# First attention of a two-block network: context from bare exponentials, sums by products with the head mask, inverse sums on ScalarE, context normalised

## The chip, the cores and the metric

The kernel runs on one core of one Trainium2 chip. The metric is the time of one execution on the device in microseconds, as the median of several runs. A core has five engines with queues of their own, which meet only at semaphores: TensorE (PE, with its weight loads PEld), VectorE (DVE), ScalarE (ACT), GpSimd (POOL) and SyncE (SP), which issues all transfers of this kernel.

## What is computed

The network is two blocks of four stages each, with residuals, on an input of 32 sequences of 32 tokens of 128 features. The change lies in the second stage, the first block's attention. Its reference, cut to what matters here:

```python
b, s, e = x.shape                     # 32, 32, 128
h, d, w = (HEADS, HEAD_DIM, WIN)      # 16, 8, 32
q = _rope_headaxis(q) / jnp.sqrt(jnp.float32(d))
k = _rope_headaxis(k)
...
scores = jnp.einsum('bcxhd,bcyhd->bhcxy', qc, k3)
...
probs = jax.nn.softmax(scores, axis=-1)
ctx = jnp.einsum('bhcxy,bcyhd->bcxhd', probs, v3).reshape(b, s, e)
return ctx @ Wo.T + bo
```

With 32 tokens there is one window, so each head of each sequence attends over its own 32 tokens. Before it a language adapter and a normalisation are computed; behind it come a linear layer by category and a mixture of low-rank experts, and in the second block experts, eight attention layers, experts again, and routed trees.

## The kernel before

All tokens stay on the chip. They are split into two halves of 16 sequences (`h`, 512 tokens each). Each half has scratch slots `z(h, k)` of 128x512 and four PSUM banks `ps[h][:, 0..3]` of 512 columns. The engines' programs are written out by hand in one block for each engine; the order of an engine's instructions is the order of its Python code, and a wait holds everything behind it on that engine.

The first attention runs in 2 NG = 8 steps `n`, with half `h = n % 2` and group `g = n // 2` of GB = 4 sequences. TensorE takes in turn, for n: the value product (L1533, four products into bank 2, after GpSimd has repeated the tokens, `b_rep`, and after ScalarE has emptied the bank two steps ago, `b_vx`), the scores (L1543, banks 3 or 0), and the context of step n - 2 (`context`, L1546 to L1558: 16 products of a 128x32 weight with 32 columns, placed at the four column positions of the array, into the columns of bank 1 that belong to the group). Two more turns at the end take the last two contexts, with eight filler products (`keep_warm`) ahead of each. ScalarE takes for n four scaled copies of the value product into one slot for each head of a quadrant (L689), and the exponential of the scores (L693). VectorE takes for n `scores`: the maximum over the keys (L1030) and the subtraction (L1031); and one step behind, `probabilities`: sum (L1037), reciprocal (L1038), multiplication (L1039) and the 32x32 block transpose (L1040) that TensorE needs for the context. `own.link` is a wait of VectorE on its own last result.

When both halves are through, ScalarE adds the value bias to each half's context in PSUM (L696, `linear`, shown in the trace under its helper's line L653), TensorE applies the output weights (L1571), VectorE adds the residual, TensorE turns the result (helper `turn`, L1458) for the category product (L1585, 128x32 weights with 128 columns, placed at the four column positions), and so on. GpSimd waits for the last context (`b_ctx`) before it clears scratch for the mixture and rounds the mixture's weights (L597 to L602); the mixture's first product is L1597.

The eight later layers use three semaphores `f_q`, `f_k`, `f_v` for the projections of each half, which TensorE computes in the order query, key, value. ScalarE's `feature_maps` loads a table of functions by hand (L783, logarithm and exponential) and `ratio` does so again (L800, the other table).

Of the kernel before, what the change touches and what calls it, by code (L numbers as in the profile page):

```python
# [11 lines left out]
ALU = mybir.AluOpType  # L12
ACT = mybir.ActivationFunctionType
AX_X = mybir.AxisListType.X

P = 128
B, S, D = 32, 32, 128
# [10 lines left out]
QUAD = 32  # L28
HPQ = QUAD // HD
HG = HEADS // HPQ  # L30
GB = 4
NG = HB // GB
# [26 lines left out]
R_L0Q, R_L0K, R_L0V = LCH, LCH + 1, LCH + 2  # L59
# [120 lines left out]
def network(nc, I, konst, out):  # L180
    ctx = ExitStack()
    with ctx:
# [113 lines left out]
        class Sems(dict):  # L296
# [4 lines left out]
        S_ = Sems()  # L301
# [1 line left out]
            dve k_mem p_mm p_mmc p_hot  # L303
            p_gw
            x_tr x_f a_hid a_relu a_mask a_out a_tr a_cond var rstd xn xn_late
            b_qk b_k b_rep b_qe b_vr b_vx b_sc b_sub b_exp b_pt b_ctx b_ctxc b_out b_res b_tr c_act
            c_pe c_out d_r1 d_z d_e d_zt d_ztc d_zl d_hid d_relu d_r2 d_out d_res d_tr d_xf
            e_xl e_w e_hid e_hi e_lo e_acc e_accc e_accd e_gx e_p1 e_p1c e_p2 e_p2c e_sum e_g1 e_g1c e_g2 e_gw e_gl e_ge e_out
            f_q f_k f_v f_ke f_qe f_ln f_qd f_den f_ratio f_u f_o f_og f_tr f_x f_y f_ft f_w1 f_h f_w2 f_w2g
            g_res g_tr g_xf  # L310
            g_xl g_w g_hid g_hi g_lo g_acc g_accc g_accd g_gx g_p1 g_p1c g_p2 g_p2c g_sum g_g1 g_g1c g_g2 g_gw g_gl g_ge g_out
            ld_n h_w h_xl h_sc h_dec h_cnt h_stc h_lb h_lbc h_hid h_relu h_mask h_hi h_lo h_acc h_accc h_s h_sub h_exp h_pt h_o h_fin"""
# [13 lines left out]
        def z(h, n, k=1):  # L326
            return Z[h][:, n, :] if k == 1 else Z[h][:, n:n + k, :]
# [15 lines left out]
        def spread(ap, n):  # L343

            return ap.unsqueeze(len(ap.shape)).to_broadcast([*ap.shape, n])
# [187 lines left out]
        def _(pool):  # L533
# [58 lines left out]
                        pool.wait_ge(S_[k + "_acc"], order.net(f - 3, 1))  # L592
                    split(arena[:, f].rearrange("p a n -> p (a n)"), lambda part: w_part(f, part), k + "_w")

            pool.wait_ge(S_["b_ctx"], 2)
            for h in HALVES:
                own.link(nc.gpsimd.memset(zg[h], 0.0))  # L597
                nc.gpsimd.memset(zg[h][:, :, 0:3, MER:MER + 1], 1.0).then_inc(S_["p_pool"], 1)
# [49 lines left out]
        def _(act):  # L648
# [3 lines left out]
            def linear(dst, src, bias, scale=1.0):  # L652
                return nc.scalar.activation(dst, src, ACT.Identity, bias=bias, scale=scale)  # L653
# [24 lines left out]
            for h in HALVES:  # L678
                act.wait_ge(S_["b_qk"], h + 1)
                for q in range(HG):  # L680
                    ins = linear(keys_by_quadrant(h)[:, :, q, :], by_batch(ps[h][:, 1, :]), key_bias[:, q:q + 1],
                                 vmask[:, q * HD:q * HD + 1])
                ins.then_inc(S_["b_k"], 1)
            for n in range(2 * NG):
                h, g = n % 2, n // 2

                act.wait_ge(S_["b_vr"], n + 1)
                for j in range(HPQ):
                    ins = nc.scalar.activation(by_head(z(h, 12 + g), j), by_head(ps[h][:, 2, :], j), ACT.Copy,  # L689
                                               scale=vmask[:, j * HD:j * HD + 1])  # L690
                ins.then_inc(S_["b_vx"], 1)
                act.wait_ge(S_["b_sub"], n + 1)
                nc.scalar.activation(z(h, 4 + g), z(h, 4 + g), ACT.Exp).then_inc(S_["b_exp"], 1)  # L693
            for h in HALVES:
                act.wait_ge(S_["b_ctx"], h + 1)
                linear(z(h, 0), ps[h][:, 1, :], cols0[:, R_L0V:R_L0V + 1]).then_inc(S_["b_ctxc"], 1)  # L696
            for h in HALVES:
                act.wait_ge(S_["b_tr"], h + 1)
                copy(xf[:, h], ps[h][:, 3, :], "c_act")
# [81 lines left out]
            def feature_maps(l, h, s):  # L781

                nc.scalar.preload_act_table_set("natural_log_exp_and_others")  # L783
                def keys():
                    act.wait_ge(S_["f_k"], l * 2 + (h + 1))
                    nc.scalar.activation(z(h, 9), ps[h][:, 2, :], ACT.Relu, bias=col(V_BK, s))
                    nc.scalar.activation(z(h, 6), ps[h][:, 2, :], ACT.Exp, bias=col(V_BK, s)).then_inc(S_["f_ke"], 1)

                act.wait_ge(S_["f_q"], l * 2 + (h + 1))
                nc.scalar.activation(z(h, 4), ps[h][:, 0, :], ACT.Exp, bias=col(V_BQ, s)).then_inc(S_["f_qe"], 1)  # L790
                keys()

# [119 lines left out]
        def _(dve):  # L912
# [110 lines left out]
            def grouped(ap, n=S):  # L1023
                return ap.rearrange("p (a s) -> p a s", s=n)
# [6 lines left out]
                V.tensor_tensor(grouped(z(h, 4 + g)), grouped(sc), spread(small[:, h, 0:16], S), ALU.subtract  # L1031
                                ).then_inc(S_["b_sub"], 1)

            def probabilities(n):
                h, g = n % 2, n // 2
                dve.wait_ge(S_["b_exp"], n + 1)
                own.link(V.tensor_reduce(small[:, h, 16:32], grouped(z(h, 4 + g)), AX_X, ALU.add))  # L1037
                own.link(V.reciprocal(small[:, h, 32:48], small[:, h, 16:32]))  # L1038
                own.link(V.tensor_tensor(grouped(z(h, 4 + g)), grouped(z(h, 4 + g)), spread(small[:, h, 32:48], S), ALU.mult))  # L1039
                V.transpose(z(h, 8 + g), z(h, 4 + g)).then_inc(S_["b_pt"], 1)  # L1040

            for n in range(2 * NG + 1):
                if n < 2 * NG:
                    scores(n)
                if n >= 1:
                    probabilities(n - 1)

            def residual(h, src, old, new, sem):
                V.tensor_tensor(new[:, h].rearrange("p i d -> p (i d)"), src, old[:, h].rearrange("p i d -> p (i d)"),
# [232 lines left out]
            def products(l, h, s):  # L1282


                ksum, kv = small[:, h, 0:HB], small[:, h, HB:2 * HB]
                dve.wait_ge(S_["f_v"], l * 2 + (h + 1))
                done = own.mark(V.scalar_tensor_tensor(z(h, 9), ps[h][:, 1, :], col(V_BV, s), z(h, 8), ALU.add, ALU.mult))
                own.step(V.reciprocal(small2[:, h, HB:2 * HB], ksum))
                own.after(done)
                return own.mark(V.tensor_reduce(kv, by_batch(z(h, 9)), AX_X, ALU.add, negate=True))  # L1290
# [161 lines left out]
        def _(pe):  # L1452
# [8 lines left out]
            def keep_warm(n, bank):  # L1461


                for _ in range(n):
                    T.matmul(bank, filler[:, :].to_broadcast([P, P]), filler[:, :].to_broadcast([P, HT]), start=True, stop=True)  # L1465
# [80 lines left out]
            def context(n):  # L1546
                h, g = n % 2, n // 2
                pe.wait_ge(S_["b_pt"], n + 1)
                pe.wait_ge(S_["b_vx"], n + 1)
                for b in range(GB):  # L1550
                    for q in range(HG):
                        r = slice(q * QUAD, (q + 1) * QUAD)
                        at = (b * HG + q) * S
                        col = (g * GB + b) * S
                        ins = T.matmul(ps[h][r, 1, col:col + S], z(h, 12 + g)[:, b * D + q * QUAD:b * D + (q + 1) * QUAD],
                                       z(h, 8 + g)[:, at:at + S], start=True, stop=True, tile_position=(0, q * QUAD))
                if g == NG - 1:
                    ins.then_inc(S_["b_ctx"], 1)  # L1558

            for n in range(2 * NG + 2):  # L1560
                if n < 2 * NG:
                    scores(n)
                if n >= 2:
                    if n >= 2 * NG:
                        keep_warm(8, ps[0][:, 0, :])
                    context(n - 2)
            for h in HALVES:
                pe.wait_ge(S_["b_ctxc"], h + 1)
# [198 lines left out]
            def project(l, h, s, n):  # L1767

                T.matmul(ps[h][:, (0, 2, 1)[n], :], wl[s][:, n * D:(n + 1) * D], cf[:, h], start=True, stop=True  # L1769
                         ).then_inc(S_[("f_q", "f_k", "f_v")[n]], 1)  # L1770

            def bias_rows(h, bank, n, s, tiles=range(TILES)):

# [275 lines left out]
```

## Time and profile before

| | |
|---|---|
| median of the runs | 622.82 us (622.18 to 623.61, 3 runs) |
| the profiled execution | 621.99 us, of which the span from the first to the last instruction is 620.1 us |
| TensorE busy | 581.6 us (94% of the span) |
| VectorE busy | 428.3 us (69%) |
| ScalarE busy | 336.7 us (54%) |
| GpSimd busy | 127.2 us (21%) |
| chain that ended last | TensorE 61%, VectorE 26%, issue 6%, ScalarE 5% |

Line numbers (L1543) are those of the kernel before; an operation that a helper records has the helper's line. The chain that ended last is followed back from the last instruction: at each step to what released it, or to the instruction before it on its engine. A timeline row gives the start, the length, the engine, the line, the operation with its operands, and how often it was repeated in one piece; a bracket at its end gives the time that the engine stood idle before it, and what ended the wait. A float32 product appears as two instructions. The ends of matmuls are modelled, and neighbouring activations overlap a little. The granted clock of TensorE is given as a share of full speed; its two levels are 1.2 and 2.4 GHz.

### The profile page before, as it was taken

Reading aid. Unit: us, or ns where it says so; the run is one execution under the profiler, and the core shown is the slowest. Engines: PE = TensorE matmul, PEld = TensorE weight load, DVE = VectorE, ACT = ScalarE, POOL = GpSimd, SP = SyncE. Lnnn points to the kernel's source line nnn. Section 1 sums busy time; section 2 is a strip of 40 time slices with the busy share of each in tenths; the row PEclk is TensorE's granted clock in tenths of the full one; section 3 lists DMA queues with packets and bytes.
Section 4 is the critical chain, followed back from the end, with each engine's and each line's share of the span. In section 5 each row is a group of like instructions: output and inputs, shape, how many; then the busy total and the mean of one; then the engine's idle time right before and its main releaser. Section 6 shows DMA issues by size and latency. Waiting matters only on the chain.

```text
span 620.1 us, 9580 instructions
## 1 busy us (share of the span) xinstructions
PE 581.6 (94%) x3303; PEld 409.0 (66%) x3303; DVE 428.3 (69%) x1029; ACT 336.7 (54%) x556; POOL 127.2 (21%) x116
## 2 busy tenths in 40 slices
PE   9676899999989999989999999999998999999997
PEld 4565677888864555647465655657476888577787
DVE  4899535577487668575867768575847566898954
ACT  4074334344436656576667566576654344498742
POOL 0320240242200021213213041211210664000000
PEclk9989999999999999999999999999999999999999
DMA  4123903550005001010101001010000000000001
GB/s 110 54 60 63 264 4 102 121 104 1 1 0 170 1 2 52 1 52 2 51 0 36 15 0 51 0 51 0 2 2 0 1 0 1 0 2 0 2 1 35
DMA packets 43995, 21.90 MB, mean 35 GB/s; under 512 B 14704, under 2 KB 41067, under 8 KB 43958
## 3 DMA queue, kind: packets, MB, share of 16 engines
q1 hardware_dynamic: 43958, 21.42, 12.9%
q8 instruction: 21, 0.34, 0.2%
q14 instruction: 16, 0.13, 0.1%
HBM read 20.82 MB, written 0.52 MB: 34 GB/s over the span
## 4 chain that ended last, share of the span: by engine, by line
PE 61%; DVE 26%; issue 6%; ACT 5%; DVEq 0%; POOL 0%; POOLq 0%
PE ps L1822 9%; PE ps L1714 9%; PE ps L1732 9%; PE ps L1816 6%; PE ps L1953 5%; PE ps L1979 4%; PE ps L1986 2%; PE ps L1791 2%; DVE small L1264 2%; DVE z L1260 2%; DVE z L1269 2%; DVE zr L1201 2%; PE ps L1465 1%; PE ps L1628 1%; PE ps L1458 1%
## 5 line engine op out<-in xcount | busy, mean ns | idle before, releaser
L748 ACT ACTIVATE zr<-ps 128x512 fp32r<-128x512 f32 x96 | 57.5, 599 | 76.4 <-PE ps L1714 72.8
L1201 DVE SCALAR_TENSOR_TENSOR zr<-ps,zr 128x512 fp32r<-128x512 f32 x96 | 64.7, 690 | 46.6 <-ACT zr L748 46.1
L545 POOL TENSOR_TENSOR rstd<-mv,minus_half 128x4 f32<-128x4 f32 x34 | 38.0, 1118 | 203.3 <-DVE mv L954 203.3
L1822 PEld LDWEIGHTS ps<-wl,z 128*128 128x128 f32 x512 | 64.1, 192 | 17.5 <-issue 9.6
L1822 PE MATMUL ps<-wl,z 128*128 128x128 f32 x512 | 68.4, 276 | 0.0
L1816 PE MATMUL ps<-cf,wl 128*128 128x512 f32 x128 | 63.2, 606 | 1.0
L1465 PE MATMUL ps<-filler 128*128 128x512 bf16 x236 | 61.4, 393 | 0.9 <-POOL filler L534 0.9
L817 ACT ACTIVATE z<-ps,vl 128x512 f32<-128x512 f32 x64 | 43.1, 687 | 25.7 <-PE ps L1816 25.6
L1732 PE MATMUL ps<-zr 128*128 128x512 f32 x144 | 46.1, 401 | 4.8 <-DVE zr L1201 4.7
L1714 PE MATMUL ps<-zr 128*128 128x512 f32 x144 | 45.1, 394 | 1.5 <-DVE zr L1129 1.5
L653 ACT ACTIVATE cf<-ps,vl 128x512 f32<-128x512 f32 x32 | 24.9, 778 | 35.0 <-PE ps L1802 34.9
L1769 PE MATMUL ps<-cf,wl 128*128 128x512 f32 x96 | 43.8, 593 | 0.0
L1432 DVE SCALAR_TENSOR_TENSOR z<-z,kc 128x512 f32<-128x512 f32 x48 | 35.5, 749 | 10.6 <-ACT z L889 9.4
L889 ACT ACTIVATE z<-ps,cols 128x512 f32<-128x512 f32 x48 | 32.9, 686 | 16.9 <-PE ps L1953 16.8
L941 DVE TENSOR_TENSOR yt<-ps,z 128x512 f32<-128x512 f32 x16 | 11.1, 691 | 44.2 <-ACT z L822 44.2
L1465 PEld LDWEIGHTS ps<-filler 128*128 128x128 bf16 x236 | 22.9, 101 | 26.2 <-issue 8.1
L1732 PE MATMUL ps<-zr,arena_r 128*128 128x512 f32 x96 | 37.5, 391 | 0.0
L1714 PE MATMUL ps<-zr,arena_r 128*128 128x512 f32 x96 | 37.5, 390 | 0.0
L1732 PEld LDWEIGHTS ps<-zr 128*128 128x128 f32 x144 | 25.8, 188 | 13.1 <-DVE zr L1201 8.6
L1816 PEld LDWEIGHTS ps<-cf,wl 128*128 128x128 f32 x128 | 21.2, 190 | 16.1 <-issue 11.5
L1714 PEld LDWEIGHTS ps<-zr 128*128 128x128 f32 x144 | 26.4, 188 | 8.1 <-issue 3.0
L1314 DVE TENSOR_TENSOR yt<-ps,z 128x256 f32<-128x256 f32 x32 | 13.3, 416 | 22.6 <-ACT z L805 22.6
(271 smaller groups left out, 1184.4 us busy)
## 6 DMA issues: line engine op xcount, KB each, us to landing
wl<-in_L_attn_W SPq DMA_DIRECT2D x16, 256.0 KB
big<-in_L_cond_weight SPq DMA_DIRECT2D x32, 64.0 KB, 1.7
arena<-in_L_cond_expert_wi SPq DMA_DIRECT2D x1, 1024.0 KB, 6.4
arena<-in_L_cond_expert_wo SPq DMA_DIRECT2D x4, 256.0 KB, 7.5
big<-in_L_ffn_q_w SPq DMA_DIRECT2D x2, 512.0 KB, 5.1
big<-in_L_ffn_k_w SPq DMA_DIRECT2D x2, 512.0 KB, 7.2
tree_v<-in_L_ffn_v_w SPq DMA_DIRECT2D x2, 512.0 KB, 7.1
arena<-in_L_cond_share_wi SPq DMA_DIRECT2D x1, 768.0 KB, 7.6
```

Of the source, the lines that this page charges most:

```text
L545: nc.gpsimd.tensor_tensor(rstd[:, half, :], mv[:, half, :, 1], minus_half[:, :], ALU.pow).then_inc(S_["rstd"], 1)
L748: nc.scalar.activation(hidden_part(h, n, 0), ps[h][:, n % 2, :], ACT.Relu).then_inc(S_[k + "_hi"], 1)
L817: nc.scalar.activation(z(h, c), ps[h][:, FFN_BANK[c], :], ACT.Gelu_apprx_tanh, bias=col(V_FF + c, s)).then_inc(S_["f_h"], 1)
L889: nc.scalar.activation(z(h, 4 + n % 3), ps[h][:, n % 2, :], ACT.Relu, bias=cols[:, R_LEAF + n:R_LEAF + n + 1]).then_inc(S_["h_relu"], 1)
L1201: V.scalar_tensor_tensor(hidden_part(h, n, 1), ps[h][:, n % 2, :], 0.0, hidden_part(h, n, 0), ALU.max, ALU.subtract).then_inc(S_[k + "_lo" ...
L1432: V.scalar_tensor_tensor(z(h, 8 + n % 3), z(h, 12 + t), kc[:, K_LEAF + c:K_LEAF + c + 1], z(h, 4 + n % 3), ALU.is_equal, ALU.mult).then_in ...
L1465: T.matmul(bank, filler[:, :].to_broadcast([P, P]), filler[:, :].to_broadcast([P, HT]), start=True, stop=True)
L1714: ins = T.matmul(ps[h][:, n % 2, :], w_part(f, a)[:, c * P:(c + 1) * P], x_part(h, b), start=(m == 0), stop=(m == 2))
L1732: ins = T.matmul(ps[h][:, 2 + f % 2, :], w_part(f, a)[:, FF + c * P:FF + (c + 1) * P], hidden_part(h, n, b), start=(c == 0 and m == 0), st ...
L1769: T.matmul(ps[h][:, (0, 2, 1)[n], :], wl[s][:, n * D:(n + 1) * D], cf[:, h], start=True, stop=True).then_inc(S_[("f_q", "f_k", "f_v")[n]], 1)
L1816: T.matmul(ps[h][:, FFN_BANK[c], :], wl[s][:, 4 * D + c * P:4 * D + (c + 1) * P], cf[:, h], start=True, stop=True).then_inc(S_["f_w1"], 1)
L1822: ins = T.matmul(ps[h][:, 2, tok(h, i)], z(h, c)[:, tok(h, i)], wl[s][:, 4 * D + FF + c * D:4 * D + FF + (c + 1) * D], start=False, stop=( ...
```

## The change

VectorE no longer sums and divides the exponentials: it only transposes them (`weights_turned`), and TensorE forms the context from the bare exponentials. Each context is followed on TensorE by four products with a 128x32 part of the head mask `vmask` as weights, which give the sums in the rows of the context, beside it in the same PSUM bank (columns 128 to 255). ScalarE takes the logarithm of the sums and the exponential of its negative (`inverse_sums`), two steps behind, with a table of functions for both loaded by hand ahead of the loop. VectorE multiplies the context by the result (`normalised_context`, three steps behind) into the slot `z(h, 3)`, from which ScalarE adds the bias. All groups use the same columns of the bank, so a context waits for the multiplication of the group before. The fillers ahead of each of the last two contexts are three instead of eight. The three projection semaphores of the later layers become one, `f_qkv`, counted in the order of the products.

```diff
@@ -303,10 +303,10 @@
             dve k_mem p_mm p_mmc p_hot
             p_gw
             x_tr x_f a_hid a_relu a_mask a_out a_tr a_cond var rstd xn xn_late
-            b_qk b_k b_rep b_qe b_vr b_vx b_sc b_sub b_exp b_pt b_ctx b_ctxc b_out b_res b_tr c_act
+            b_qk b_k b_rep b_qe b_vr b_vx b_sc b_sub b_exp b_pt b_ctx b_root b_mul b_ctxc b_out b_res b_tr c_act
             c_pe c_out d_r1 d_z d_e d_zt d_ztc d_zl d_hid d_relu d_r2 d_out d_res d_tr d_xf
             e_xl e_w e_hid e_hi e_lo e_acc e_accc e_accd e_gx e_p1 e_p1c e_p2 e_p2c e_sum e_g1 e_g1c e_g2 e_gw e_gl e_ge e_out
-            f_q f_k f_v f_ke f_qe f_ln f_qd f_den f_ratio f_u f_o f_og f_tr f_x f_y f_ft f_w1 f_h f_w2 f_w2g
+            f_qkv f_ke f_qe f_ln f_qd f_den f_ratio f_u f_o f_og f_tr f_x f_y f_ft f_w1 f_h f_w2 f_w2g
             g_res g_tr g_xf
             g_xl g_w g_hid g_hi g_lo g_acc g_accc g_accd g_gx g_p1 g_p1c g_p2 g_p2c g_sum g_g1 g_g1c g_g2 g_gw g_gl g_ge g_out
             ld_n h_w h_xl h_sc h_dec h_cnt h_stc h_lb h_lbc h_hid h_relu h_mask h_hi h_lo h_acc h_accc h_s h_sub h_exp h_pt h_o h_fin"""
@@ -592,7 +592,7 @@
                         pool.wait_ge(S_[k + "_acc"], order.net(f - 3, 1))
                     split(arena[:, f].rearrange("p a n -> p (a n)"), lambda part: w_part(f, part), k + "_w")
 
-            pool.wait_ge(S_["b_ctx"], 2)
+            pool.wait_ge(S_["b_ctx"], 2 * NG)
             for h in HALVES:
                 own.link(nc.gpsimd.memset(zg[h], 0.0))
                 nc.gpsimd.memset(zg[h][:, :, 0:3, MER:MER + 1], 1.0).then_inc(S_["p_pool"], 1)
@@ -681,6 +681,16 @@
                     ins = linear(keys_by_quadrant(h)[:, :, q, :], by_batch(ps[h][:, 1, :]), key_bias[:, q:q + 1],
                                  vmask[:, q * HD:q * HD + 1])
                 ins.then_inc(S_["b_k"], 1)
+            nc.scalar.preload_act_table_set("natural_log_exp_and_others")
+
+            def inverse_sums(n):
+                h, g = n % 2, n // 2
+                inv = z(h, 4 + g)[:, 0:GB * S]
+                act.wait_ge(S_["b_ctx"], n + 1)
+                nc.scalar.activation(inv, ps[h][:, 1, GB * S:2 * GB * S], ACT.Ln).then_inc(S_["b_root"], 1)
+                act.wait_ge(S_["b_root"], 2 * n + 1)
+                nc.scalar.activation(inv, inv, ACT.Exp, scale=-1.0).then_inc(S_["b_root"], 1)
+
             for n in range(2 * NG):
                 h, g = n % 2, n // 2
 
@@ -691,9 +701,12 @@
                 ins.then_inc(S_["b_vx"], 1)
                 act.wait_ge(S_["b_sub"], n + 1)
                 nc.scalar.activation(z(h, 4 + g), z(h, 4 + g), ACT.Exp).then_inc(S_["b_exp"], 1)
-            for h in HALVES:
-                act.wait_ge(S_["b_ctx"], h + 1)
-                linear(z(h, 0), ps[h][:, 1, :], cols0[:, R_L0V:R_L0V + 1]).then_inc(S_["b_ctxc"], 1)
+                if n >= 2:
+                    inverse_sums(n - 2)
+            for h in HALVES:
+                inverse_sums(2 * NG - 2 + h)
+                act.wait_ge(S_["b_mul"], 2 * NG - 1 + h)
+                linear(z(h, 0), z(h, 3), cols0[:, R_L0V:R_L0V + 1]).then_inc(S_["b_ctxc"], 1)
             for h in HALVES:
                 act.wait_ge(S_["b_tr"], h + 1)
                 copy(xf[:, h], ps[h][:, 3, :], "c_act")
@@ -782,11 +795,11 @@
 
                 nc.scalar.preload_act_table_set("natural_log_exp_and_others")
                 def keys():
-                    act.wait_ge(S_["f_k"], l * 2 + (h + 1))
+                    act.wait_ge(S_["f_qkv"], l * 6 + (3 * h + 2))
                     nc.scalar.activation(z(h, 9), ps[h][:, 2, :], ACT.Relu, bias=col(V_BK, s))
                     nc.scalar.activation(z(h, 6), ps[h][:, 2, :], ACT.Exp, bias=col(V_BK, s)).then_inc(S_["f_ke"], 1)
 
-                act.wait_ge(S_["f_q"], l * 2 + (h + 1))
+                act.wait_ge(S_["f_qkv"], l * 6 + (3 * h + 1))
                 nc.scalar.activation(z(h, 4), ps[h][:, 0, :], ACT.Exp, bias=col(V_BQ, s)).then_inc(S_["f_qe"], 1)
                 keys()
 
@@ -1031,19 +1044,24 @@
                 V.tensor_tensor(grouped(z(h, 4 + g)), grouped(sc), spread(small[:, h, 0:16], S), ALU.subtract
                                 ).then_inc(S_["b_sub"], 1)
 
-            def probabilities(n):
+            def weights_turned(n):
                 h, g = n % 2, n // 2
                 dve.wait_ge(S_["b_exp"], n + 1)
-                own.link(V.tensor_reduce(small[:, h, 16:32], grouped(z(h, 4 + g)), AX_X, ALU.add))
-                own.link(V.reciprocal(small[:, h, 32:48], small[:, h, 16:32]))
-                own.link(V.tensor_tensor(grouped(z(h, 4 + g)), grouped(z(h, 4 + g)), spread(small[:, h, 32:48], S), ALU.mult))
                 V.transpose(z(h, 8 + g), z(h, 4 + g)).then_inc(S_["b_pt"], 1)
 
-            for n in range(2 * NG + 1):
+            def normalised_context(n):
+                h, g = n % 2, n // 2
+                dve.wait_ge(S_["b_root"], 2 * n + 2)
+                V.tensor_tensor(z(h, 3)[:, g * GB * S:(g + 1) * GB * S], ps[h][:, 1, 0:GB * S], z(h, 4 + g)[:, 0:GB * S],
+                                ALU.mult).then_inc(S_["b_mul"], 1)
+
+            for n in range(2 * NG + 3):
                 if n < 2 * NG:
                     scores(n)
-                if n >= 1:
-                    probabilities(n - 1)
+                if 1 <= n < 2 * NG + 1:
+                    weights_turned(n - 1)
+                if n >= 3:
+                    normalised_context(n - 3)
 
             def residual(h, src, old, new, sem):
                 V.tensor_tensor(new[:, h].rearrange("p i d -> p (i d)"), src, old[:, h].rearrange("p i d -> p (i d)"),
@@ -1283,7 +1301,7 @@
 
 
                 ksum, kv = small[:, h, 0:HB], small[:, h, HB:2 * HB]
-                dve.wait_ge(S_["f_v"], l * 2 + (h + 1))
+                dve.wait_ge(S_["f_qkv"], l * 6 + (3 * h + 3))
                 done = own.mark(V.scalar_tensor_tensor(z(h, 9), ps[h][:, 1, :], col(V_BV, s), z(h, 8), ALU.add, ALU.mult))
                 own.step(V.reciprocal(small2[:, h, HB:2 * HB], ksum))
                 own.after(done)
@@ -1547,22 +1565,28 @@
                 h, g = n % 2, n // 2
                 pe.wait_ge(S_["b_pt"], n + 1)
                 pe.wait_ge(S_["b_vx"], n + 1)
+                if n >= 2:
+                    pe.wait_ge(S_["b_mul"], n - 1)
                 for b in range(GB):
                     for q in range(HG):
                         r = slice(q * QUAD, (q + 1) * QUAD)
                         at = (b * HG + q) * S
-                        col = (g * GB + b) * S
-                        ins = T.matmul(ps[h][r, 1, col:col + S], z(h, 12 + g)[:, b * D + q * QUAD:b * D + (q + 1) * QUAD],
-                                       z(h, 8 + g)[:, at:at + S], start=True, stop=True, tile_position=(0, q * QUAD))
-                if g == NG - 1:
-                    ins.then_inc(S_["b_ctx"], 1)
+                        T.matmul(ps[h][r, 1, b * S:(b + 1) * S], z(h, 12 + g)[:, b * D + q * QUAD:b * D + (q + 1) * QUAD],
+                                 z(h, 8 + g)[:, at:at + S], start=True, stop=True, tile_position=(0, q * QUAD))
+
+                for q in range(HG):
+                    r = slice(q * QUAD, (q + 1) * QUAD)
+                    ins = T.matmul(ps[h][r, 1, GB * S:2 * GB * S].rearrange("p (b s) -> p b s", b=GB), vmask[:, 0:QUAD],
+                                   z(h, 8 + g).rearrange("p (b q s) -> p b q s", b=GB, q=HG)[:, :, q, :],
+                                   start=True, stop=True, tile_position=(0, q * QUAD))
+                ins.then_inc(S_["b_ctx"], 1)
 
             for n in range(2 * NG + 2):
                 if n < 2 * NG:
                     scores(n)
                 if n >= 2:
                     if n >= 2 * NG:
-                        keep_warm(8, ps[0][:, 0, :])
+                        keep_warm(3, ps[0][:, 0, :])
                     context(n - 2)
             for h in HALVES:
                 pe.wait_ge(S_["b_ctxc"], h + 1)
@@ -1767,7 +1791,7 @@
             def project(l, h, s, n):
 
                 T.matmul(ps[h][:, (0, 2, 1)[n], :], wl[s][:, n * D:(n + 1) * D], cf[:, h], start=True, stop=True
-                         ).then_inc(S_[("f_q", "f_k", "f_v")[n]], 1)
+                         ).then_inc(S_["f_qkv"], 1)
 
             def bias_rows(h, bank, n, s, tiles=range(TILES)):
```

## Rows read from the trace of the kernel before

**Rows 1.** Chain that ended last, 29 to 80 us: start us, length us, what.

```profile
42.75 1.65 PE ps L1533 x8
44.40 1.72 PE ps L1543 x8
...
53.57 0.59 DVE small L1030
...
54.18 0.69 DVE z L1031
54.87 0.60 DVE small L1037
...
55.50 0.26 DVE small L1038
...
55.79 0.70 DVE z L1039
...
56.51 0.71 DVE z L1040
57.22 0.59 DVE small L1030
...
65.04 1.85 PE ps L1465 x8
...
67.37 1.98 PE ps L1571 x16
...
71.66 1.99 PE ps L1585 x64
...
75.07 1.94 PE ps L1597 x16
```

**Rows 2.** Timeline of one step of the loop, TensorE and ScalarE.

```profile
53.62 0.46 PE L1555 MATMUL ps<-z 128*32 128x32 f32 x32 [1.22 <-DVE z L1040]
...
54.01 1.16 PE L1533 MATMUL ps<-w_att,z 128*128 128x128 f32 x8
...
54.91 0.63 ACT L693 ACTIVATE z<-z 128x512 f32<-128x512 f32 x1 [1.99 <-DVE z L1031]
55.01 1.06 PE L1543 MATMUL ps<-z 128*128 128x128 f32 x8
...
55.44 1.13 ACT L689 ACTIVATE z<-ps,kc 128x128 f32<-128x128 f32 x4
```

**Rows 3.** Windows: length, each engine's busy us (instructions), granted clock, DMA share, GB/s.

```profile
42.30:46.00 3.70, 3.70 (x48) 3.47 (x48) 3.45 (x6) 1.77 (x5) 0.00 (x0) 0.61 0.24 64
...
54.00:58.00 4.00, 2.79 (x62) 2.54 (x52) 3.83 (x8) 1.66 (x5) 0.00 (x0) 1.00 0.27 37
```

**Rows 4.** Timeline at the start of the loop, 36 to 43 us.

```profile
36.77 1.18 ACT L689 ACTIVATE z<-ps,kc 128x128 f32<-128x128 f32 x4
...
38.27 1.06 PE L1533 MATMUL ps<-w_att,z 128*128 128x128 f32 x8
...
42.29 0.46 PE L1555 MATMUL ps<-z 128*32 128x32 f32 x32 [2.08 <-DVE z L1040]
```

**Rows 5.** Groups by line and shape (busy us, mean ns), and ScalarE's timeline about a load.

```profile
L1164 DVE TENSOR_TENSOR gexp<-ps,gsm 128x128 f32<-128x128 f32 x1 | 0.3, 291 | 0.0
...
L753 ACT ACTIVATE gh<-ps 128x128 f32<-128x128 f32 x4 | 0.9, 275 | 2.2 <-PE ps L1672 2.2
...
300.61 1.28 ACT L800 ACT_TABLE_LOAD   x1
301.91 0.78 ACT L653 ACTIVATE cf<-ps,vl 128x512 f32<-128x512 f32 x1
```

**Rows 6.** Timeline at the end of the loop: TensorE, ScalarE, GpSimd.

```profile
66.91 0.46 PE L1555 MATMUL ps<-z 128*32 128x32 f32 x32
...
67.45 0.69 ACT L653 ACTIVATE z<-ps,cols 128x512 f32<-128x512 f32 x1 [1.64 <-PE ps L1555]
...
68.73 0.72 POOL L600 CAST lora_r<-lora_all 96x640 fp32r<-96x640 f32 x1
```

## What was predicted before the run

> **What bounds the kernel now.** The busy shares of the whole span are no guide, because the edit touches one stage, so I went first to the chain of waits, cut to the stretch from 29 to 80 us, and looked for the first attention's loop in it. From 46 us to the last context the chain lies on VectorE alone [rows 1]. One step n (one half h and one group g of four sequences; eight steps) is six VectorE instructions in a row: maximum, subtraction, sum, reciprocal, multiplication, transpose, 0.59 + 0.69 + 0.60 + 0.26 + 0.70 + 0.71 = 3.55 us with gaps of some 0.02 us, and the next step begins 57.22 - 53.57 = 3.65 us later. The timeline of that step says how far the other engines are from it [rows 2]: TensorE waits 1.22 us for the transpose before each context, ScalarE waits 1.99 us for each subtraction. TensorE's own work per step is 0.39 (context, start to the start of the value product) + 1.00 (to the scores) + 1.06 = 2.45 us. ScalarE's own work is 0.53 us (exponential, to the start of the next copy) and some 1.03 us (four scaled copies). So the stage is bound by VectorE with 1.2 us of room on TensorE, and after it the chain goes to TensorE (output product, turns, categories) with nothing beside it that could hide or swallow a shift.
>
> One step is out of pattern: in step 3 value product and scores took 1.65 + 1.72 = 3.37 us [rows 1] where a usual step has 2.06 [rows 2]. The granted clock says why: 0.61 of full between 42.3 and 46 us, so part of it at 1.2 GHz, against 1.00 between 54 and 58 [rows 3]; just before, TensorE had stood still for 2.08 us [rows 4]. That is 1.3 us on the present path.
>
> **What the change takes away.** Sum, reciprocal and multiplication leave VectorE: 0.60 + 0.26 + 0.70 = 1.56 us and three gaps a step. In their place comes one multiplication of 128x128 from PSUM, 0.29 us by the nearest row [rows 5]. VectorE's step becomes 0.65 + 0.69 + 0.71 + 0.29 + gaps = 2.45 us.
>
> **What it adds on TensorE.** Four products a step of 128 columns onto 32 output partitions each, in the four column positions in turn. The trace has the very form: the category product (64 instructions for 32 such products) takes 1.99 us, 31 ns an instruction [rows 1], so four products, eight instructions, take 0.25 us. The other end is the price of products that don't share the array: eight instructions of 128 columns at 1.06 us [rows 2]. I take 0.25, as shape and positions are those of the category product; the upper end is a rival below. TensorE's step becomes 2.45 + 0.25 = 2.70 us. That is the new bound of the loop, 0.25 above VectorE's.
>
> **What it adds on ScalarE.** A logarithm and an exponential of 128x128 a step; the row for a 128x128 activation from PSUM is 0.275 us [rows 5], so about 0.31 + 0.20 with the hop between them, and ScalarE's step is 0.53 + 1.03 + 0.51 = 2.07 us. It is in order, so I checked who stands behind its new wait. Measured from the end of the scores of step m: subtraction done at 1.44, exponential from 1.47, logarithm of step m-2 from 2.00. The sums that it waits for were finished 0.6 us after those scores, so the wait is over before it is reached. Behind it are the copies of step m+1, which start at 2.5 and are asked for by TensorE only two steps later. The multiplication of step m-3 on VectorE comes at 2.2 to 2.5, its inverse was ready a step earlier, and the new wait of TensorE (the context of step m-1 needs that product, since PSUM columns are used again) is met at 2.5, where TensorE arrives at 2.7. The room there is 0.2 us, the smallest of the loop.
>
> **The table load.** A load now stands ahead of the loop on ScalarE, between the masked keys and the first copy. The row: 1.28 us, and the next activation starts 0.02 us behind it [rows 5]; activations overlap by 0.1 us, a load does not, so the first copy, now at 36.77 [rows 4], starts at 38.2 and ends at 39.4. Nothing hides it: TensorE's value product of step 2 waits for that copy and moves from 38.27 [rows 4] to 39.4. Its scores end at 39.4 + 2.06 = 41.46. In return the idle of 2.08 us that preceded the low clock is gone, since the context of step 0 (its exponential ends at 39.8, its transpose at 40.6) finds its operand ready when TensorE comes to it. I take the clock as full from there. The Trainium skill says something else of the load: "ScalarE: Activation LUTs", section "What ACT_TABLE_LOAD costs", adds a drain of about 1.38 us to the 1.28, and by it my sum would be 617.3; the row of the next activation [rows 5] speaks against it.
>
> **The sum.** Scores of step 7 end at 41.46 + 5 x 2.70 = 54.96 us. Then the tail, from that moment: transpose of step 6 done at 2.17, product of step 4 at 2.49, so context 6 starts at 57.5 and with its sums ends at 58.14. Three fillers instead of eight, 3/8 of 1.85 us [rows 1], bring TensorE to 58.84; transpose 7 (58.2) and product 5 (58.5) are done, context 7 and sums end at 59.48. ScalarE inverts step 6 from 58.2, VectorE multiplies until 59.1, ScalarE's biased copy of half 0 runs from 59.15 to 59.85; logarithm and exponential of step 7 until 60.35, product until 60.7, copy of half 1 until 61.4 (0.69 us as now [rows 6]). The tail is thus longer than now, where the copy follows context 7 (66.91 [rows 6]) at once. The last half of the output product, 0.99 of 1.98 us [rows 1], ends at 62.4, where it now ends at 67.37 + 1.98 = 69.35. Gain 6.9 us.
>
> **Behind the stage.** All that follows on the chain moves by the same 6.9 us unless a load arrives late. GpSimd's memsets wait for the last context as now. It went on to the mixture's weights at 68.73 without a wait [rows 6], so they had landed by then; TensorE needs them at 75.07 [rows 1], in future at 68.2, which bounds the loss there at 0.5 us, and I take none. The merged projection semaphore counts the same products in the same order: zero, with nothing that could cover or uncover it.
>
> From the profiled execution's 621.99 us that makes 615.1; the median of the runs shown, 622.82, lies 0.83 above, so the median forecast is **615.9 us**.
>
> **The rivals.**
> *The ring through ScalarE and VectorE binds.* If hops and waits add 0.4 us more than I count, the product of step m-3 is late for the context and a step takes 3.1: 5 x 0.4 = 2.0, so 617.9 us. For it speaks the room of 0.2 us; against it that all other rooms are over 0.5. Chance 0.12.
> *The table load costs as much again.* The first copy comes another 1.3 us late and all behind it: 617.2 us. The skill's page named above has this rule. Against it: the activation right behind a load [rows 5]. Chance 0.04.
> *The sums don't share the array*, so that the change doesn't relieve the loop but gives its time to TensorE: 1.06 - 0.25 = 0.81 us more in five steps and for both last contexts, 7 x 0.81 = 5.7, so 621.6 us, about no change. Against it stands the category product. Chance 0.05.
> *Slower: the clock stays at its lower level through the loop.* With five fillers fewer twice, and a pause of a microsecond at its start, TensorE may be granted 1.2 GHz where it is now the bound. A step then takes 3.37 [rows 1] for 2.06, and context with sums some 1.0 for 0.64: 1.7 us more, five steps 8.5, output product some 1.3: 625.7 us. It decides from the fourth of five such steps, 4 x 1.7 = 6.8. Against it: at 54 to 58 us TensorE was busy 2.79 of 4 us at full clock [rows 3], and will be busier. Chance 0.03. That the clock falls for one step, as now, costs 1.3 and belongs to the forecast's own range.
>
> **How the numbers follow.** Forecast 0.76 at 615.9. Its range: a step no shorter than VectorE's 2.45 gives 5 x 0.25 = 1.25 less, no load loss, some 0.8 us between runs: 613.8. Above: one step at the low clock 1.3, the ScalarE ring 2.0 or the load 1.3, not all at once: 619.0. That takes in the first two rivals and leaves out the last two and a little of the rest. A measurement of this kernel can tell 0.2%, 1.25 us, from no change. Faster: 0.76 + 0.12 + 0.04 = 0.92; same: 0.05; slower: 0.03.
>
> **What would show it.** In the profile of the changed kernel: VectorE no longer on the chain through the loop but TensorE's value product, scores and context; 2.70 us from one value product to the next; eight instructions of the new sums line in about 0.25 us; a load of 1.28 us and the first copy near 38.2; granted clock near 1.00 from 42 us; the output product ending near 62.4; everything behind it shifted alike. A step of 3.1 us with TensorE waiting for the new multiplication, sums of 1 us, or a clock of 0.6 through the loop would each prove me wrong.

## The result and the profile after

| | before | after |
|---|---|---|
| median | 622.19 us (622.07 to 623.61, 5 runs) | 616.83 us (616.68 to 618.92, 5 runs) |
| profiled execution, span | 621.99, 620.1 us | 617.32, 615.5 us |
| TensorE busy | 581.6 us (94%) | 581.7 us (95%) |
| VectorE busy | 428.3 us (69%) | 418.5 us (68%) |
| ScalarE busy | 336.7 us (54%) | 341.7 us (56%) |

The ratio is 0.9912 with a 95% interval of 0.9897 to 0.9927: 5.4 us faster by the medians, 4.7 us in the profiled executions. Forecast were 6.9.

The chain of waits of the changed kernel, in order of time as in [rows 1], shows the load, the loop and its tail:

```profile
38.05 1.28 ACT L684
...
39.34 1.15 ACT z L699 x4
...
40.63 1.13 PE ps L1551 x8
...
48.57 1.09 PE ps L1551 x8
49.66 0.89 PE ps L1561 x8
50.55 0.39 PE ps L1574 x32
50.94 0.26 PE ps L1579 x8
51.20 1.09 PE ps L1551 x8
...
54.92 0.91 PE ps L1561 x8
...
57.89 0.19 DVE z L1055
...
58.21 0.43 PE ps L1574 x26
...
59.94 0.72 ACT z L653
...
61.52 0.73 ACT z L653
...
62.29 1.16 PE ps L1595 x8
```

VectorE has left the loop's chain. A step is value product (L1551), scores (L1561), context (L1574) and sums (L1579), 51.20 - 48.57 = 2.63 us, and the eight instructions of the sums take 0.26 us. The scores of step 7 end at 55.83 and the output product at 62.29 + 1.16 = 63.45, where it ended at 69.35 before [rows 1]. The timeline of one step shows how little room VectorE and ScalarE have left (a bracket is the idle time before an instruction):

```profile
49.41 0.63 ACT L703 ACTIVATE z<-z 128x512 f32<-128x512 f32 x1 [0.47 <-DVE z L1044]
...
49.91 0.25 DVE L1055 TENSOR_TENSOR z<-ps,z 128x128 f32<-128x128 f32 x1
...
50.23 0.31 ACT L692 ACTIVATE z<-z 128x128 f32<-128x128 f32 x1
...
50.59 0.69 DVE L1043 TENSOR_REDUCE small<-ps 128x16 f32<-128x512 f32 x1 [0.42 <-PE ps L1561]
```

In this step VectorE waits 0.42 us for TensorE, and ScalarE 0.47 for VectorE. Four windows of the same execution, with the granted clock as the third number from the end, as in [rows 3]:

```profile
28.00:31.00 3.00, 2.25 (x6) 0.89 (x4) 0.69 (x1) 0.00 (x0) 0.00 (x0) 0.50 0.20 57
...
30.00:33.00 3.00, 1.49 (x4) 0.73 (x3) 2.68 (x5) 1.12 (x2) 1.24 (x3) 0.50 0.17 48
33.00:36.00 3.00, 3.00 (x12) 1.73 (x12) 2.46 (x5) 2.41 (x5) 1.60 (x3) 0.71 0.23 63
...
49.00:51.00 2.00, 2.00 (x54) 1.81 (x53) 1.57 (x4) 1.56 (x6) 0.00 (x0) 1.00 0.16 47
```

The loop has its full clock. But from 28 us until some time before 36, ahead of all that was changed, TensorE was at 1.2 GHz. VectorE's key bias, the last step ahead of the keys, starts at 31.62 and not at 31.19, ScalarE then waits 0.59 us between the keys of the two halves for TensorE, and so the first copy starts at 39.34 and not at 38.2. That was not so in the kernel before.

Further down the two executions do not run in parallel either. The lead of the changed kernel is 5.9 us at the end of the output product, 6.2 in the layers 1 to 4, and 4.6 at the end. Of that 1.6 us go in two later layers, which no edit touched. In the timeline of the changed kernel, at one place of each later layer, GpSimd's subtraction of the mean (L613) meets VectorE's clamp of the queries (L1287):

```profile
323.81 1.04 POOL L613 TENSOR_TENSOR yt<-yt,mv 128x512 f32<-128x512 f32 x1 [6.86 <-DVE mv L967]
323.82 1.32 DVE L1287 TENSOR_SCALAR z<-z 128x512 f32<-128x512 f32 x1
...
428.55 0.43 DVE L1287 TENSOR_SCALAR z<-z 128x512 f32<-128x512 f32 x1
...
428.67 1.21 POOL L613 TENSOR_TENSOR yt<-yt,mv 128x512 f32<-128x512 f32 x1 [6.86 <-DVE mv L967]
```

and in the kernel before, in the layer that answers to the first pair (there the clamp is L1269):

```profile
330.07 1.33 POOL L613 TENSOR_TENSOR yt<-yt,mv 128x512 f32<-128x512 f32 x1 [6.87 <-DVE mv L954]
330.08 0.43 DVE L1269 TENSOR_SCALAR z<-z 128x512 f32<-128x512 f32 x1
```

In the first six of these seven layers the two start within 0.03 us of each other, and one of them loses (in the last, the second pair above, the clamp is 0.12 us ahead): either VectorE's clamp takes 1.3 us for 0.43, or GpSimd's subtraction 1.33 for 1.04. When the clamp loses, the chain is 0.83 us longer. It lost in 4 of 7 layers of the kernel before and in 6 of 7 of the changed one.

### The profile page after: what moved, and what is told of

Same layout as the page of the kernel before. It is cut to its first block, busy times and chain, and to the rows that moved or that the text cites. A ratio compares the mean times of both kernels' runs of the same rounds, so it can differ in the third digit from the quotient of the medians.

```text
span 615.5 us, 9725 instructions
## 1 busy us (share of the span) xinstructions
PE 581.7 (95%) x3357; PEld 408.4 (66%) x3357; DVE 418.5 (68%) x1013; ACT 341.7 (56%) x573; POOL 125.7 (20%) x116
## 4 chain that ended last, share of the span: by engine, by line
PE 63%; DVE 23%; ACT 6%; issue 6%; SPq 1%; DMA 0%; DVEq 0%; POOL 0%
PE ps L1846 10%; PE ps L1738 9%; PE ps L1756 9%; PE ps L1840 6%; PE ps L1977 5%; PE ps L2003 4%; PE ps L2010 2%; DVE z L1287 2%; PE ps L1815 2%; DVE small L1282 2%; DVE z L1278 2%; DVE zr L1219 2%; PE ps L1652 1%; PE ps L1476 1%; DVE xn L983 1%
## 5 line engine op out<-in xcount | busy, mean ns | idle before, releaser
L1483 PE MATMUL ps<-filler 128*128 128x512 bf16 x226 | 58.5, 390 | 0.9 <-POOL filler L534 0.9
L1826 PE MATMUL ps<-kc,xn 128*128 128x128 f32 x128 | 22.8, 288 | 7.4 <-POOL xn L620 5.2
```

## The experiments

My theory was that the stage itself gave what was forecast (TensorE's step with the shared sums as the new bound, a bare load, a longer tail), and that the clock ahead of the loop and the race in the layers took the rest. The rivals: that the ring through ScalarE and VectorE binds the loop, that the load is hidden or dearer, and that the rest is drift. Times below are medians; each is beside runs of the kernel before on the same chip (622.3 to 622.8 us).

**The race in the layers, taken from both kernels.** GpSimd's subtraction waits until VectorE's queries are formed:

```diff
                     pool.wait_ge(S_["var"], norm_count(l - 1, 1, 1) + 2)
+                    pool.wait_ge(S_["f_qd"], l * 2 + 1)
                     own.step(nc.gpsimd.tensor_tensor(yt[:, 1], ...
```

> The changed kernel, and in each later layer GpSimd's subtraction of the mean (second half) waits until VectorE has formed the queries of the first half (f_qd). Theory A (a race in the later layers decides part of the time): in the profile of the changed kernel VectorE's clamp of the queries took 1.31 us in 6 of 7 layers, where it began 0.01 us behind that subtraction, and 0.43 us in the other; each such loss is 0.83 us on the chain. With the order fixed all seven take 0.43 us and the time falls by 6 x 0.83 = 5.0 us to about 612. Theory B (the difference further down is only drift between executions): no change, 616 to 618; or slower by up to 1 us, as GpSimd's part of the layer starts 1.2 us later.

> The kernel before with the same wait. Theory A: 4 of 7 layers lost the race in its profile, so the time falls by 4 x 0.83 = 3.3 us to about 619, and the difference between this and the changed kernel with the wait is the first attention's alone, without the luck of the race: 7 us where the changed kernel meets no low clock ahead of the loop, 5.9 where it does. Theory B: no change, 622 to 623.

Measured: 615.41 us (613.97 to 615.64), ratio 0.9874 [0.9858, 0.9890], and 620.86 us (620.19 to 623.22), ratio 0.9973 [0.9963, 0.9984]. All runs of one line of the kernel together (count; shortest, median and longest in ns), first the clamp of the changed kernel, then clamp and subtraction with the order:

```profile
L1287 DVE TENSOR_SCALAR z<-z x16: 420/424/1317, 184.7 to 438.8; 128x512 f32<-128x512 f32 x16
```

```profile
L1288 DVE TENSOR_SCALAR z<-z x16: 419/424/429, 186.2 to 436.9; 128x512 f32<-128x512 f32 x16
...
L614 POOL TENSOR_TENSOR yt<-yt,mv x7: 1353/1354/1359, 221.8 to 427.8; 128x512 f32<-128x512 f32 x7
```

No clamp loses any more, the race is real, and from layer 1 on the two ordered profiles keep the same distance to 0.02 us. The gain by the medians is 1.4 and 1.8 us, not 5.0 and 3.3, for two reasons. The subtraction now always takes 1.35 us and starts later: a whole layer, from one clamp of the first half to the next, takes 34.35 us with the order, where the won race gave 34.14 and the lost one 34.96. So the order saves 0.61 us on a lost race and costs 0.21 on a won one. From the clamp of layer 1 to that of layer 7 the changed kernel took 428.55 - 218.96 = 209.59 us and takes 426.42 - 220.43 = 205.99, 3.6 us less; the kernel before gains 2.0 in the same way. The difference of the two, 1.6 us, is what the race took from the change. The other reason is the clock: after_order's profile has it at 0.52 from 40 to 43 us, just behind the pause of TensorE at the load, and at 0.66 from 180 to 185, and so it reaches layer 0 1.46 us later than the changed kernel's profile.

**The clock, held up in both kernels.** Fillers in the pauses, on top of the order:

```diff
-                if h == 0:
-                    keep_warm(4, ps[1][:, 1, :])
+                keep_warm((13, 5)[h], ps[1][:, 1, :])
...
             for n in range(2 * NG + 2):
+                if n == 2:
+                    keep_warm(4, ps[0][:, 0, :])
```

In the kernel before the last two lines stand instead ahead of `context(0)`, with seven fillers.

> The changed kernel with the order of the run after_order and with filler products in three pauses of TensorE: 13 instead of 4 ahead of the first half's keys, 5 ahead of the second half's, 4 ahead of the value product of step 2, where TensorE waits for the copy behind the table load. Theory A (the clock falls in one of these pauses in every execution, at a place that varies, and costs 0.6 to 1.3 us): granted clock near 1.00 from 25 to 50 us, scores of step 7 ending 1.0 us earlier than in after_order's profile when measured from the start, executions closer together, time 614.3 us against 615.4. Theory B (the clock falls for another reason, or fillers don't count): a stretch of 3 us near 0.5 remains, no change or slower by up to 0.5 us.

> The kernel before with the order of before_order and fillers in its pauses: 13 and 5 at the same two places, and 7 ahead of the context of step 0. Theory A: clock near 1.00, the 1.3 us of slow value product and scores in step 3 gone, 619.7 us against 620.9; the difference to after_warm is then the first attention's own. It would be 29.3 us of eight VectorE steps of 3.65 against the changed loop: some 5.5 to 6 us, since with a full clock the kernel before gains 1.3 and the changed one 1.0. Theory B: no change.

Measured: 613.23 us (612.72 to 613.83), ratio 0.9854 [0.9839, 0.9869], and 619.53 us (619.35 to 620.18), ratio 0.9956 [0.9942, 0.9969]. Both show a clock of 1.00 from 25 to 60 us. This pair is the change with the clock held up around the loop and without the race: 6.3 us by the medians, 6.6 between the profiled executions (619.79 and 613.15). By the chains, from VectorE's key bias, which the edit doesn't touch, to the end of the output product, first before_warm:

```profile
31.24 0.22 DVE key_bias L1013
...
67.06 1.98 PE ps L1573 x16
```

and after_warm:

```profile
30.56 0.23 DVE key_bias L1026
...
36.30 1.28 ACT L685
...
60.55 1.16 PE ps L1597 x8
```

The stage took 69.04 - 31.24 = 37.80 us and takes 61.71 - 30.56 = 31.15: 6.65 us. That the profiled executions differ by nearly the same is in part chance. after_warm reaches the key bias 0.68 us earlier, which no edit explains, and loses 0.87 us between the output product and layer 0, where its clock fell once more:

```profile
175.00:180.00 5.00, 2.70 (x8) 2.02 (x9) 4.04 (x7) 0.93 (x2) 0.00 (x0) 0.81 0.00 0
180.00:185.00 5.00, 4.87 (x16) 2.52 (x15) 3.18 (x6) 3.25 (x5) 0.00 (x0) 0.85 0.26 67
```

In the kernel before, with its low clock, the stage took 69.35 - 31.19 = 38.16 us, from this row on:

```profile
31.19 0.22 DVE key_bias L1012
```

So the slow step 3 cost 0.36 us, and not the 1.3 that TensorE lost in it: the chain of waits ran through TensorE there, yet VectorE, at work on the step before, would have been free only 0.3 us earlier.

**The table load moved ahead of the keys**, and no fillers ahead of step 2, as their pause goes:

```diff
+            nc.scalar.preload_act_table_set("natural_log_exp_and_others")
             act.wait_ge(S_["p_hot"], 5)
             for h in HALVES:
                 act.wait_ge(S_["b_qk"], h + 1)
...
-            nc.scalar.preload_act_table_set("natural_log_exp_and_others")
```

> after_warm with the table load of the first attention moved ahead of the masked keys, where ScalarE idles for over ten microseconds, and without the four fillers ahead of step 2, whose pause it removes. Theory A (the load of 1.28 us is bare, as forecast): the first copy starts as the keys end, the value product of step 2 comes 1.2 us earlier, and since VectorE's transpose of step 0 then binds, the end of the output product comes 0.9 us earlier; 612.3 us against 613.2. Theory B (something else holds step 2, so the load was hidden): no change. Theory C (a switch costs a drain of as much again): 2.2 us gained, or the same loss in the new place.

Measured: 611.86 us (611.40 to 612.95), ratio 0.9830 [0.9816, 0.9845]. Its chain:

```profile
31.03 0.22 DVE key_bias L1025
...
39.73 0.63 DVE z L1050
40.40 0.46 PE ps L1573 x32
...
60.11 1.16 PE ps L1594 x8
```

From key bias to the end of the output product 61.27 - 31.03 = 30.24 us, 0.91 less than after_warm: the load was bare, the gain is as expected, and what now holds the first context back is VectorE's transpose of step 0. The medians differ by 1.4 us. Between the profiled executions, 1.29 us apart, 0.71 us more lie between the output product and layer 0, where the clock fell in after_warm (175 to 185 us) and not here, and 0.47 go off again, as this one reaches the key bias that much later. This version is the fastest of all here.

**The sums computed twice.**

```diff
-                for q in range(HG):
+                for q in [*range(HG), *range(HG)]:
                     r = slice(q * QUAD, (q + 1) * QUAD)
                     ins = T.matmul(ps[h][r, 1, GB * S:2 * GB * S]...
```

> after_warm with the four products for the sums done twice in each step (same operands, same place, same results). Theory A (TensorE bounds the loop, and the four column positions share the array): a step grows from 2.63 by 0.22 to 0.26, the end of the output product comes 8 x 0.25 = 1.9 us later, 615.1 us. Theory B (the ring through ScalarE and VectorE bounds it): the second set hides, step 2.63, at most 0.5 us later at the end. If the products did not share the array, a step would grow by 1 us.

Measured: 615.35 us (615.10 to 615.53), ratio 0.9885 [0.9870, 0.9900]; 2.1 us above after_warm. The chain of one step:

```profile
45.15 1.09 PE ps L1551 x8
...
47.13 0.39 PE ps L1574 x32
47.52 0.48 PE ps L1579 x16
48.00 1.09 PE ps L1551 x8
```

The second set costs 0.22 us, and the step grows by the same 0.22, to 2.85. So TensorE binds the loop and nothing hides there. Four products in the four column positions cost 0.22 to 0.26 us, where the eight instructions of full products took 1.06 [rows 2]. The ring through ScalarE and VectorE is out.

**The fillers of the tail.** Eight again, on after_warm (`keep_warm(3, ...)` becomes `keep_warm(8, ...)`), and none, on after_hoist (`keep_warm(0, ...)`):

> after_warm with eight fillers again ahead of each of the last two contexts. Theory A: the first five more hide in the wait for the transpose but for 0.1 us, the second five delay the last context, and with it the sums, by 1.1 us: 614.4 us against 613.2; so the shorter fillers are part of the gain. Theory B (the last context waits for the multiplication two steps before anyway): no change. With the clock at full in the tail of after_warm, more fillers have nothing to give back.

> after_hoist without any filler ahead of the last two contexts. Theory A (the fillers hold the last context back by 0.65 us, and the clock doesn't need them): the last context follows the one before at once, the end of the output product 0.6 us earlier, 611.2 us against 611.9, clock 1.00 in the tail. Theory B (the clock falls in the longer pauses): clock near 0.5 for some 3 us after the loop, and 0.5 to 1.5 us slower than after_hoist.

Eight: 614.88 us (614.31 to 615.48), ratio 0.9877 [0.9862, 0.9893], 1.65 us above after_warm; 1.10 of it in the stage, which takes 63.42 - 31.17 = 32.25 us. The last context stands behind the second eight:

```profile
57.96 1.85 PE ps L1484 x8
59.81 0.39 PE ps L1574 x32
```

None: ratio 0.9843 [0.9821, 0.9866], no better than after_hoist, and not of a piece. Executions of 611.43, 611.54 and 613.02 us stand beside two of 615.65 and 615.93 (the profiled one is the first of these two; one of 1461.29 us is left out of the ratio). Windows of the profiled one:

```profile
55.00:58.00 3.00, 1.46 (x80) 1.10 (x80) 2.25 (x6) 1.79 (x6) 0.00 (x0) 0.89 0.24 23
58.00:61.00 3.00, 2.34 (x17) 2.05 (x10) 0.44 (x2) 1.92 (x4) 1.21 (x4) 0.50 0.21 52
61.00:64.00 3.00, 3.00 (x13) 2.08 (x12) 1.38 (x2) 0.00 (x0) 0.00 (x0) 0.50 0.62 175
```

Behind two pauses in the tail the clock fell to half for six microseconds, over the output product and the fillers behind it. So the theory of the clock holds in two of five executions. That the tail is shorter without fillers isn't shown: the fastest execution, 611.43 us, is no faster than the fastest of after_hoist, 611.40. Without them nothing is gained, at the risk of some 4 us. The three fillers earn their place; to drop the other five was worth the 1.1 us.

**The inverse on VectorE.** One part undone; ScalarE's logarithm and exponential and the table load ahead of the loop go with it:

```diff
-                dve.wait_ge(S_["b_root"], 2 * n + 2)
+                dve.wait_ge(S_["b_ctx"], n + 1)
+                V.reciprocal(z(h, 4 + g)[:, 0:GB * S], ps[h][:, 1, GB * S:2 * GB * S]).then_inc(S_["b_root"], 1)
+                dve.wait_ge(S_["b_root"], n + 1)
```

> One part undone: the inverse of the sums by one reciprocal of 128x128 on VectorE, read from PSUM, in place of logarithm and exponential on ScalarE, and so without the table load; otherwise after_hoist. Theory A (the gain needs ScalarE's inverse, since VectorE has only 0.2 us of room in a step): the reciprocals of the trace (178 ns for 4 columns, 253 for 16, 353 for 32) extend to some 0.95 us for 128, VectorE's step becomes some 3.4 us and binds, five steps cost 0.75 each, the tail is about as long: 4 us more than after_hoist, 615.9. Theory B (the load was the price of ScalarE's inverse, and VectorE's step hides in TensorE's): within 0.5 us of after_hoist, 611.9.

Measured: 616.45 us (615.91 to 617.75), ratio 0.9906 [0.9891, 0.9920], 4.6 us above after_hoist. The group of the reciprocals (busy us, mean ns):

```profile
L1043 DVE RECIPROCAL z<-ps 128x128 f32<-128x128 f32 x8 | 7.4, 926 | 0.0
```

VectorE binds again, with a step of 3.11 us by its chain:

```profile
45.51 0.85 DVE z L1043
...
48.62 0.85 DVE z L1043
```

My 3.4 added whole lengths of instructions that overlap a little: on the chain the reciprocal counts 0.85 us and the transpose 0.62 of its 0.71. Of the 7.7 us between before_warm (619.53) and after_hoist (611.86), 4.6 hang on the inverse being on ScalarE; by the chains 3.65 of that lie in the stage (65.25 - 31.36 = 33.89 us).

**Another order in the layers.** GpSimd waits for the clamp alone, which counts on `f_qd` too, so that the products of the queries are its even counts:

```diff
-                return own.mark(V.tensor_scalar(z(h, 4), z(h, 4), 1.0, 1.0, ALU.min, ALU.subtract))
+                V.tensor_scalar(z(h, 4), z(h, 4), 1.0, 1.0, ALU.min, ALU.subtract).then_inc(S_["f_qd"], 1)
+                return l * 4 + (2 * h + 1)
...
+                    pool.wait_ge(S_["f_qd"], l * 4 + 1)
```

> after_warm with another order in the later layers: GpSimd's subtraction waits for VectorE's clamp alone, not for the product behind it. Theory A (the order costs what GpSimd starts later: the half layer took 10.32 us with the wait, 9.90 where the race was won, 10.74 where it was lost): 0.42 us less in six of seven layers, 2.5 us, so 610.7 against 613.2. Theory B (GpSimd's subtraction of 1.35 us beside VectorE is what costs, not its start): no change.

Measured: 613.60 us (613.07 to 615.75), ratio 0.9866 [0.9845, 0.9887], no gain on after_warm. In its timeline the subtraction is back at 1.04 us, but now VectorE's formation of the keys, two instructions on, pays:

```profile
321.85 1.04 POOL L614 TENSOR_TENSOR yt<-yt,mv 128x512 f32<-128x512 f32 x1 [7.45 <-DVE z L1288]
322.41 1.03 DVE L1279 SCALAR_TENSOR_TENSOR z<-z 128x512 f32<-128x512 f32 x1
```

1.03 us for the 0.68 that it takes in after_order's timeline. A layer takes 34.41 us, where the first order gave 34.35. (The half layers of the expectation leave out that with the first order the rest of the layer is 0.2 us shorter.) The theory of the later start falls: in both orders an instruction of one of the two engines is longer, and the order only chooses which.

**Left open.** A second set of columns in the same PSUM bank, so that a context need not wait for VectorE's multiplication of the group before, wasn't tried. What that wait costs in the tail is left open.

## Why the prediction was right, and where it was wrong

The time lies in the range and the sign is right; the gain was put 1.5 us too high. Step by step:

- *TensorE becomes the bound of the loop, 2.70 us a step.* Right: 2.63 us, and after_twice shows that it is the bound.
- *Four products for the sums in 0.25 us, by the category product's row.* Right: 0.26. The other end of that term, 1.06, was never near.
- *ScalarE's step has room.* Right, with 0.47 us of waiting left to it.
- *The load is bare and costs 1.28 us.* Right: the copy starts 0.01 us behind it. The rival with a drain as in "ScalarE: Activation LUTs" of the Trainium skill, section "What ACT_TABLE_LOAD costs", is not borne out here: the row has 1.28 us and nothing behind it.
- *The tail.* From the scores of step 7 to the end of the output product I had 62.4 - 54.96 = 7.4 us; it took 63.45 - 55.83 = 7.6. These 0.2 us too few and the 0.07 too many in each of five steps partly cancel.
- *The first copy starts at 38.2.* Wrong by 1.1 us, and this is one of the two steps that failed. I took the start of the loop from one execution as fixed. The clock fell at another place in each profile: at 43 to 46 us in the kernel before, 28 to 35 in the changed one, 40 to 43 and 180 to 185 in after_order. Two of the changed kernel's five executions show a mean clock of 0.994, three 0.999; with fillers it stays up from 25 to 60 us in both kernels.
- *All that follows moves by the same 6.9 us.* Wrong, the other step that failed: the two engines' race in the layers went against the changed kernel in two layers more, 1.6 us in the profiled pair. How it went in the other executions isn't recorded. 0.35 us came back in layer 0, at a wait of VectorE whose cause stays open. It is no chance: from clamp to clamp layer 0 takes 34.2 us in every profile with the inverse on ScalarE, and 34.5 to 34.6 in the three of the kernel before and in after_recip.
- *The slow step 3 costs 1.3 us on the present path.* Wrong as a reading, though the sum did not use it: 0.36 us by before_warm.
- *VectorE's step is 2.45 us*, the lower bound of the range. Too high: without the reciprocal's 0.85 the chain of after_recip leaves some 2.25. Nothing came to hang on it, as TensorE binds.

Of the sum, 6.9 us, the pair with the clock held up shows 6.65 in the stage by the chains; against the kernel before as it was, with its low clock, it is 38.16 - 31.15 = 7.0. So the mechanism and the size of the stage were right to some 0.3 us. The rest of the error is the clock ahead of the loop, some 1.1 us, and the race, 1.6, less what layer 0 gave back. That the time still lies in the range is in part luck: the range held a low clock within the loop and no race.

## What to carry to other kernels

When an engine leaves a loop's chain, price the new step on every engine; here TensorE's was known to 0.07 us because the trace held a product of the same shape and positions. Then look, outside the stage, for two engines that start within a few hundredths of a microsecond of each other and lengthen each other, and for thin stretches of TensorE: beside a change of 5.4 us they gave or took 1.6 us (the race) and 0.4 to 4 us (the clock) here. For a term read from the chain of waits, ask what the other engine would have done without it; a slow stretch on the chain is not all cost.

## What the runs showed of the hardware

VectorE's clamp and GpSimd's subtraction, both from and to SBUF, hardly overlap: 0.43 and 1.04 us undisturbed, 1.31 or 1.33 for the one that loses. The Trainium skill has the rule in "SBUF — State Buffer", section "Who interferes with whom": the two engines share a pair of ports, and when VectorE runs in a mode that uses both of its ports, which its `tensor_scalar` can, the one that issues first holds the pair for its whole instruction. The lengths agree: a clamp that starts at 323.82, 0.01 us behind the subtraction, ends at 325.14, 0.29 us after the subtraction's end at 324.85. Who issued first can't be read from the starts at this distance: at 330.07 in the kernel before the subtraction's record is the earlier one by the same 0.01 us, and there the clamp won.

TensorE's clock fell to its lower level behind pauses of one to two and a half microseconds within sparse work, and not each time: behind the same pause of 2.37 us ahead of layer 0 it was 0.66 in after_order (180 to 185 us) and 1.00 in the changed kernel. A tail without fillers lost the clock in the profiled execution of 615.65 us; the one of 615.93 has the same mean clock, 0.992, and those of 611.43 and 611.54 have 0.999. And a reciprocal of 128x128 on VectorE takes 0.93 us, three times the 0.29 us of a multiplication of that shape.
